# Expert products of the first layer in split fp16 instead of fp32, with the splitting on GpSimd

### Which function is being tuned?

```python
H = jax.nn.gelu(xf @ W1 + b1, approximate=False)            # 256 hidden
probs = jax.nn.softmax((H @ Wg + bg) / TEMP, axis=-1)
assign = jnp.argmax(probs, axis=-1)
out = jnp.zeros_like(xf)
for e in range(Wd.shape[0]):                                # 8 experts
    y = H @ Wd[e] + bd[e]
    sel = (assign == e)[:, None]
    out = out + jnp.where(sel, probs[:, e:e + 1] * y, 0.0)
```

### What does the change do?

Each fp32 operand of the expert products is split into an fp16 high part (the rounded value) and an fp16 low part (the rounded rest). The product is then formed from three fp16 products for each half of the hidden layer, low x high, high x low and high x high, so six to a tile, summed in PSUM in fp32. GpSimd splits the activations for two tiles at a time (`parted`), two steps ahead of its sums, into two alternating buffers; it splits the weights once, at the head of the layer. For room, three buffers are dropped, halved or shared (`hc`, `rs`, `kf`).

```diff
+    k.wdhi = k.early("wdhi", [P, 2, EXPERTS * C], FP16)
+    k.wdlo = k.early("wdlo", [P, 2, EXPERTS * C], FP16)
...
-        rs = sb("l0_rs", [P, 2, HALF], F32)
+        rs = sb("l0_rs", [P, 2, HALF // 2], F32)
...
-        lowk = sb("l0_lowk", [P, 2, T, C], F32)
+        kf = lowk = sb("l0_lowk", [P, 2, T, C], F32)
         qf = sb("l0_qf", [P, 2, HALF], F32)
-        kf = sb("l0_kf", [P, 2, T, C], F32)
...
+        hhi = sb("l0_hhi", [P, 2, 2, 2 * P], FP16)
+        hlo = sb("l0_hlo", [P, 2, 2, 2 * P], FP16)
...
-        hc = sb("l0_hc", [P, T, C], F32)
...
+                def parted(pair, m):
+
+                    j, at, side = m // 4, slice((m % 4) * 2 * P, (m % 4 + 1) * 2 * P), m % 2
+                    if m % 4 == 0:
+                        passed(pool, k.seen, E["gelu"], pair * 4 + 2 + j + 1)
+                    if m > 1:
+                        passed(pool, k.seen, E["y"], pair * 16 + 2 * m - 2)
+                    pool.tensor_copy(hhi[:, side], hT[:, j, :, at]).then_inc(E["hhi"], 1)
+                    passed(pool, k.seen, E["hhi"], pair * 8 + m + 1)
+                    pool.tensor_tensor(hlo[:, side], hT[:, j, :, at], hhi[:, side], ALU.subtract).then_inc(E["hlo"], 1)
+
                 def back(pair):
 
+                    for m in range(2):
+                        parted(pair, m)
                     for m in range(8):
+                        if m < 6:
+                            parted(pair, m + 2)
                         sums(pair, m)
 
+                wd = k.wd[:].rearrange("p a e c -> p a (e c)")
                 pool.memset(vx[:, :, :, C:C + 1], 1.0).then_inc(s.clear, 1)
+                pool.tensor_copy(k.wdhi[:], wd).then_inc(s.clear, 1)
+                passed(pool, k.seen, s.clear, 2)
+                pool.tensor_tensor(k.wdlo[:], wd, k.wdhi[:], ALU.subtract).then_inc(s.clear, 1)
...
                 def hidden(pair, j, c):
 
                     done("hid", pair * 4 + 2 * c + j + 1)
+                    done("hlo", pair * 8 + 4 * j + 4)
...
+                    if n == 0 and first(pair):
+                        pe.wait_ge(s.clear, 3)
+                    if n % 2 == 0:
+                        done("hlo", pair * 8 + n // 2 + 9)
                     bank = ps[6 + n % 2]
+                    side, tokens = n // 2 % 2, slice(n % 2 * P, (n % 2 + 1) * P)
                     for c in range(2):
-                        last = pe.matmul(bank, lhsT=hT[:, j, c, t * P:(t + 1) * P], rhs=k.wd[:, c].rearrange("p e c -> p (e c)"),
-                                         start=(c == 0), stop=(c == 1))
+                        pe.matmul(bank, lhsT=hlo[:, side, c, tokens], rhs=k.wdhi[:, c], start=(c == 0), stop=False)
+                        pe.matmul(bank, lhsT=hhi[:, side, c, tokens], rhs=k.wdlo[:, c], start=False, stop=False)
+                        last = pe.matmul(bank, lhsT=hhi[:, side, c, tokens], rhs=k.wdhi[:, c], start=False, stop=(c == 1))
                     last.then_inc(E["y"], 1)
...
+                    hc = xt[:, j]
```

More of the change, by code:

```diff
@@ L643 @@
             "vx", "kf", "qf", "ctx", "cx", "num", "den", "aT", "proj", "x2", "cen3", "sq3", "var3", "sd3", "xn3",
-            "hid", "gelu", "gate", "lg", "eg", "tr", "xt", "y", "y_taken", "pt", "tree", "h", "var4", "sd4", "gT", "gturn", "wsel", "wturn", "wT", "cc", "rs", "bc", "numS")
+            "hid", "gelu", "gate", "lg", "eg", "tr", "xt", "y", "y_taken", "pt", "tree", "h", "var4", "sd4", "gT", "gturn", "wsel", "wturn", "wT", "cc", "rs", "bc", "numS", "hhi", "hlo")
 class Link:
@@ L746, in sums @@
                         .then_inc(E["h"], 1)
+                def parted(pair, m):
[7 more added lines that the diff above has]
+                    pool.tensor_tensor(hlo[:, side], hT[:, j, :, at], hhi[:, side], ALU.subtract).then_inc(E["hlo"], 1)
                 def back(pair):
+                    for m in range(2):
+                        parted(pair, m)
                     for m in range(8):
+                        if m < 6:
+                            parted(pair, m + 2)
                         sums(pair, m)
+                wd = k.wd[:].rearrange("p a e c -> p a (e c)")
                 pool.memset(vx[:, :, :, C:C + 1], 1.0).then_inc(s.clear, 1)
+                pool.tensor_copy(k.wdhi[:], wd).then_inc(s.clear, 1)
+                passed(pool, k.seen, s.clear, 2)
+                pool.tensor_tensor(k.wdlo[:], wd, k.wdhi[:], ALU.subtract).then_inc(s.clear, 1)
                 pool.sem_inc(E["tree"], 2)
+                pool.sem_inc(E["hlo"], 8)
                 pool.sem_inc(E["h"], 8)
@@ L1133, in moments @@
                     link(dve.tensor_scalar(mean, mean, 1.0 / C, None, ALU.mult))
-                    link(dve.tensor_tensor(hc[:], here, wide(mean, C), ALU.subtract))
-                    link(dve.tensor_tensor(hc[:], hc[:], hc[:], ALU.mult))
-                    dve.tensor_reduce(k.rstd[:, ds(b * T, T)], hc[:], X, ALU.add).then_inc(E["var4"], 1)
+                    link(dve.tensor_tensor(hc, here, wide(mean, C), ALU.subtract))
+                    link(dve.tensor_tensor(hc, hc, hc, ALU.mult))
+                    dve.tensor_reduce(k.rstd[:, ds(b * T, T)], hc, X, ALU.add).then_inc(E["var4"], 1)
                 def slot(link, n, front, back):
```

### What does the profiler show before the change?

One profiled execution on the slowest core, in us unless ns is written; L12 is line 12 of the kernel. 1 busy time (PEld: TensorE's weight loads), 2 busy tenths in 40 slices (PEclk: granted clock), 3 DMA queues, 4 the chain that ended last, 5 costly groups with the idle time before them and its releaser, 6 DMA issues. The chain is left out here.

```text
span 4934.4 us, 105574 instructions
## 1 busy us (share of the span) xinstructions
PE 4631.5 (94%) x42323; PEld 2051.7 (42%) x42323; DVE 3639.3 (74%) x6356; ACT 3153.1 (64%) x3450; POOL 2212.3 (45%) x2149
## 2 busy tenths in 40 slices
PE   5999979999999999999999979999999999999965
PEld 3434423333333333333333334444444444444433
DVE  4666756666666666666666668888888888888878
ACT  2433426666666666666666638888888888888844
POOL 2233243333323232333333346666666666666656
PEclk9999989999999999999999979999999999999966
DMA  4211100000000000000000000000000000000001
GB/s 102 69 52 52 52 1 1 1 1 1 1 1 1 1 1 1 1 1 1 1 1 1 1 1 3 2 2 2 2 2 2 2 2 2 2 2 2 2 7 28
DMA packets 43620, 51.39 MB, mean 10 GB/s; under 512 B 33416, under 2 KB 33544, under 8 KB 43144
## 3 DMA queue, kind: packets, MB, share of 16 engines
q1 hardware_dynamic: 40440, 44.03, 3.3%
q10 hardware_dynamic: 2704, 0.72, 0.1%
HBM read 39.73 MB, written 4.19 MB: 9 GB/s over the span
## 5 line engine op out<-in xcount | busy, mean ns | idle before, releaser
L1686 DVE TENSOR_REDUCE a_mp<-psum 128x1 f32<-128x512 f32 x2072 | 1323.6, 685 | 668.1 <-PE psum L1563 654.4
L2412 DVE TENSOR_REDUCE f_mp<-psum 128x1 f32<-128x512 f32 (+2 forms) x2352 | 1471.5, 682 | 187.3 <-PE psum L2234 171.1
L1531 ACT ACTIVATE a_prob<-psum,escale 128x1024 f32<-128x1024 f32 x1024 | 1087.0, 1111 | 523.9 <-PE psum L1612 523.9
L2194 ACT ACTIVATE f_prob<-psum,escale_f 128x1024 f32<-128x1024 f32 x1152 | 1248.2, 1113 | 215.8 <-PE psum L2311 108.0
L1620 PE MATMUL psum<-a_prob,a_v 128*64 128x512 f32 x4104 | 993.7, 605 | 0.0
L2234 PE MATMUL psum<-f_kf,f_qf 64*128 64x512 f16 (+2 forms) x3658 | 651.6, 307 | 41.2 <-DVE f_mp L2412 32.1
L2048 POOL TENSOR_SCALAR f_hi<-f_raw,part 128x512 f16<-128x512 f32 x324 | 507.2, 1565 | 392.9 <-ACT f_raw L2152 386.6
L1451 POOL TENSOR_TENSOR a_u<-a_og,a_inv 128x512 f32<-128x512 f32 x129 | 134.5, 1042 | 1166.4 <-DVE a_inv L1701 1166.4
L2324 PE MATMUL psum<-f_prob,f_vh 128*32 128x512 f32 (+3 forms) x6144 | 614.7, 495 | 9.1 <-DVE f_oc L2434 7.3
L2303 PE MATMUL psum<-f_qf,f_kf 64*128 64x512 f16 (+3 forms) x3074 | 505.1, 327 | 18.6 <-ACT f_og L2157 18.2
L1620 PEld LDWEIGHTS psum<-a_prob,a_v 128*64 128x64 f32 x4104 | 248.8, 136 | 504.6 <-issue 501.0
(11 more groups left out here) (440 smaller groups left out, 6729.5 us busy)
## 6 DMA issues: line engine op xcount, KB each, us to landing
idx<-in_itok_BS_dram SPq DMA_DIRECT2D x36, 512.0 KB, 6.0
idx<-in_itok_BS_dram SPq DMA_DIRECT2D x54, 256.0 KB, 6.9
idx<-in_x_dram SPq DMA_DIRECT2D x18, 256.0 KB, 3.6
a_qh<-a_rowT SPq DMA_DIRECT2D x258, 1.0 KB
out_dram<-h SPq DMA_DIRECT2D x16, 256.0 KB, 2.6
f_qf<-f_rowT SPq DMA_DIRECT2D x130, 4.0 KB, 1.7
wd<-in_L_ffn_Wd_dram SPq DMA_DIRECT2D x2, 256.0 KB
bd<-in_L_ffn_bd_dram ACTq DMA_DIRECT2D x16, 2.0 KB
```

The lines of the kernel that those rows point to most:

```text
L1531: act.activation(prob[:, part], k.psum[:, pair:pair + 2].rearrange("p b n -> p (b n)"), ACT.Exp, scale=k.escale[:]).then_inc(s.read, 1)
L1686: dve.tensor_reduce(mp[:, tg % 2, t + 4 * r, c:c + 1], bank_of(j + r), X, ALU.max)\
L2194: act.activation(prob[:, u % NPF], k.psum[:, pair:pair + 2], ACT.Exp, scale=k.escale_f[:])\
L2412: dve.tensor_reduce(side[:, at[0]:at[-1] + 1:step], bank_of(j + r)[:, 0:len(at) * width].rearrange("p (a b) -> p a b", b=width), X, ALU.ma ...
```

### How fast was the old version?

| | before |
|---|---|
| time, median of 3 runs | 4938.34 us (4937.33 to 4940.33) |
| the profiled execution | 4936.12 us, its span 4934.4 us |
| TensorE busy | 4631.5 us (94%) |
| VectorE busy | 3639.3 us (74%) |
| ScalarE busy | 3153.1 us (64%) |
| GpSimd busy | 2212.3 us (45%) |
| stretch 200 to 600 us: TensorE / VectorE / ScalarE / GpSimd busy | 379.8 / 277.7 / 165.1 / 126.1 us |
| granted TensorE clock in that stretch | 1.00 of full speed |

### What was expected?

TensorE, nearly always busy but woven with a VectorE and ScalarE chain, was taken to bound the first layer's rounds, GpSimd the last. Seven rounds gave -31 us, the tail +10: -21 us, or 4917 us, range 4895 to 4936.

### Faster or slower?

The kernel needs nearly the same time, 0.41% less.

| | before | after |
|---|---|---|
| time, median of 6 runs each | 4938.23 us (4936.34 to 4940.33) | 4917.98 us (4916.85 to 4918.70) |
| ratio after / before | | 0.9959, 95% interval 0.9946 to 0.9972 |
| span of the profiled execution | 4934.4 us | 4916.3 us |

What follows compares the result with a forecast made beforehand.

Steps and rivals of the forecast that it cites:

- The two large terms: First layer: seven rounds with a front give 31 us; the last round's tail costs a net 10 us.
- What is taken from TensorE: First layer's expert tiles: fp16 products remove 69 us over 128 tiles, by the timeline's pace nearer 8 us a round.
- About half of it is swallowed by waits: Rounds with a front: about half of TensorE's saving goes to waits, 4.5 us kept each, 31 us over seven.
- The cause of the loss: Rounds with a front: shorter expert tiles leave TensorE waiting for the front chain, such as the second reciprocal of 1.75 us.
- The last round: First layer's last round, paced by GpSimd: six splits of 1.95 us add 12 us, less perhaps 2 from an earlier start.
- GpSimd keeps up in the other rounds: First layer's other rounds: GpSimd needs 43 us of some 70 and should keep up.
- The weight split at the head: First layer's head: about four times one tile pair's work, lies beside the first front and costs nothing.
- The other side: Every round's last slots: longer GpSimd rounds cost 5 us each, 35 us of loss, 4952 us; slower by over 0.2%: 0.07.

### Why was the prediction right in its result and off in some of its terms?

The forecast was 4917 us with a range of 4895 to 4936; measured were 4917.98 us, against 4938.23 us before. The change forms each expert tile from fp16 products instead of fp32 ones and lets GpSimd split the operands. The main cause of the gain: six fp16 products take 1.30 us a tile where the two fp32 products took 1.71 us. That is 47.7 us less TensorE work in the seven rounds in which the front of one pair runs beside the back of another, and of it those rounds kept 31.2 us. The main cause why it isn't more: TensorE's idle time in these rounds grew by 16.5 us, for want of expert work to cover the front's dependent steps, and the last round got 9.7 us longer, because GpSimd, which paces it, has the splits to do.

By the profiled executions the sum is -31.2 in the seven rounds, +9.7 in the last, +2.3 at the head and +1.1 in the second layer, or -18.1 us; the forecast was -31 and +10. The two large terms were right. That the median came within 1 us of the forecast is luck: two terms were put at nothing, and the kernels' own runs spread over 2 to 4 us.

- **What is taken from TensorE: 69 us in all, or 8 us a round.** Over-sized. Measured: 50.8 us in the eight rounds, and 47.7 / 7 = 6.8 us in a full one. The fp32 price of 1.84 us a tile was the group's busy time by its count, and that holds the run-out at the end of each burst of matmuls: two tiles' burst is 3.70 us long where its eight starts, 0.427 us apart, make 3.42. The fp16 price of 0.216 us came from another group, of the second layer, and equals the distance from start to start, so it holds none. Record to record the fp32 tile takes 4 x 0.427 = 1.71 us, and 16 tiles save 6.6 us.
- **About half of it is swallowed by waits, 4.5 us a round kept.** The amount kept was right, 31.2 / 7 = 4.46 us, but as the difference of two wrong numbers: 8 less 3.5 in the forecast, 6.8 less 2.35 in the trace. The share lost is 35 percent, not half. The right amount is luck in so far as the two errors cancelled.
- **The cause of the loss: TensorE waits for the front's dependent steps, the second reciprocal for one, once the expert tiles no longer fill the time.** Right. It is shown for the reciprocals by an experiment, for the rest by the trace alone. The growing waits are for reciprocals (7.3 us), keys (6.8) and turned gate weights (2.0, which are a step of the back and not of the front). At the keys the filler got 0.94 us shorter and a wait of 0.98 us appeared, with the keys ready as long after their projection as before. With the reciprocals cut from 1.75 to 0.3 and 0.4 us in both kernels, the change brought 40.3 us in the rounds instead of 31.2. With the splits on GpSimd thinned to almost nothing the rounds took 483.3 us, against 483.5 with the full splits.
- **The last round: 12 us longer by GpSimd, less 2.** Right. It took 49.3 us instead of 39.6; with the splits thinned to almost nothing, 40.9, and the whole kernel 4907.7 us. A split took the 0.61 + 1.15 us that were read from the second layer. The set of sums with its split took 5.28 us in place of 3.44, so a split adds 1.84 us where 1.95 was forecast: the 0.18 us between operations are paid once.
- **GpSimd keeps up in the other rounds.** Right: 268.9 us busy in 483.5, no wait of TensorE's there is for it, and with the splits thinned the rounds stayed as long.
- **The weight split at the head costs nothing.** This step failed, if for little. It runs beside the first one-hot comparisons and stretches four of them from 2.74 to 3.50 us, and TensorE's first product waits 6.3 us for them instead of 5.5. The profiled head was 2.3 us longer. With the split held back the comparisons took 2.74 us again and the kernel 4915.4 us, in ranges that overlap; the other microsecond and a half lies within what TensorE's clock does to the first front: in three kernels with the same weight split at the head, the first gate copy came at 135.8, 137.1 and 140.1 us. The work was also put at four times that of a pair of tiles; it is 1.04 + 2.12 = 3.2 us, less than twice.
- **The other side (GpSimd holds back the crowded last slots of every round, 4952 us).** It didn't come about. It may be near: with only four products to a tile VectorE waited 13.1 us for GpSimd's sums in the seven rounds, where the changed kernel shows no such wait. Whether TensorE lost anything by it isn't shown.

A second step of the same kind is worth less than the first. With two more products left out of each tile TensorE's work in the rounds fell by another 38.5 us and the rounds by 11.5, at a granted clock of 0.97 instead of 1.00.

### What carries over to other kernels?

Where one engine carries both a dependent chain and filler work that covers the chain's latencies, price a cut of the filler step by step: what goes beyond the next dependent result is waiting. Of 0.94 us saved ahead of the keys nothing was left here, and over all steps of a round two thirds were. Take the price of a matmul from start to start inside a burst, in both of the types that are compared, and not from a group's busy time by its count. When work moves to a helper engine, look for the stretch where that engine already runs without a gap, here the last round without a front, because there every microsecond of it counts, however idle the engine is on average.

### What did the runs show of the hardware?

- Some of VectorE's operations get longer beside GpSimd's splits. Its busy time in the seven rounds rose from 354.2 to 367.0 us, and fell to 355.0 us with the splits thinned, at no gain for the rounds. Most of it is in the variance for the second layer: the 13 squarings of 512 columns took 9.0 us before, 14.9 after and 9.0 with the splits thinned, the 13 small scalings of the mean 2.2, 7.4 and 2.5 us. The one-hot comparisons (1024 columns, int32 to bf16) took 52.4, 55.3 and 54.8 us, so little of theirs is the splits'.
- Four such comparisons at the head took 3.50 us beside GpSimd's rounding of the weights (1.04 us), and 2.74 us without it. The Trainium skill, SBUF — State Buffer, section Who interferes with whom, says that VectorE and GpSimd share a pair of ports, and that `tensor_scalar`, which these comparisons are, can enter the modes that contend for it when its operands meet certain conditions. The trace agrees in that the comparisons lost 0.76 us; it doesn't show the mode that they ran in.
- TensorE's granted clock in the last round was 0.97 before, 0.89 after the change and 0.77 with four products. After the change it stood at 1.00 for the first 25 us of the round and fell only behind them, where GpSimd sets the pace, every 5.28 us. With the weights' split held back it was 0.63 and 0.69 in the second and third 5 us of the round; GpSimd's unbroken stretch then began 17.2 us after the gate copy instead of 15.3, and the round took 51.8 us instead of 49.3. So two executions of nearly the same kernel can differ by 2 us there without the change having a part in it.
- GpSimd stood 7.2 us between the rounding and the subtraction of the weights, with nothing that the profile shows to wait for, in the changed kernel; that gap was as long, 7.1 to 7.4 us, in the three other runs that kept the split at the head. Its cause wasn't tried.
